# The first half's rows, normalised during batch 6 instead of batch 7, with the Gelu at the turn of the halves

**Profiler page.** One profiled execution on the slowest core, in us unless ns is written; L12 is line 12 of the kernel. 1 busy time (PEld: TensorE's weight loads), 2 busy tenths in 40 slices (PEclk: granted clock), 3 DMA queues, 4 the chain that ended last, 5 costly groups with the idle time before them and its releaser, 6 DMA issues.

```text
span 584.5 us, 18173 instructions
## 1 busy us (share of the span) xinstructions
PE 522.3 (89%) x7326; PEld 384.7 (66%) x7326; DVE 327.7 (56%) x739; ACT 296.5 (51%) x573; POOL 181.4 (31%) x246
## 2 busy tenths in 40 slices
PE   1968898999999999999999998999977978899996
PEld 1645666676667767667676676767555644589995
DVE  6574684676478377547837853773946573611100
ACT  4422555575675657557576664757526422133331
POOL 6133423433343261243235233323730010141112
PEclk9978999999999999999999998999967997999999
DMA  8559776745764864675386567129792590049500
GB/s 256 155 177 273 209 206 194 203 146 160 220 183 149 232 192 132 188 225 152 128 255 171 167 190 217 51 86 270 222 375 79 186 389 3 1 123 389 194 8 12
DMA packets 67403, 104.75 MB, mean 179 GB/s; under 512 B 7332, under 2 KB 46165, under 8 KB 67332
## 3 DMA queue, kind: packets, MB, share of 16 engines
q1 hardware_dynamic: 53220, 88.98, 49.6%
q10 hardware_dynamic: 13296, 13.12, 7.5%
q0 software_dynamic: 816, 1.58, 0.8%
HBM read 78.12 MB, written 25.59 MB: 177 GB/s over the span
## 4 chain that ended last, share of the span: by engine, by line
PE 70%; DVE 13%; ACT 4%; issue 4%; DMA 4%; SPq 3%; POOL 0%; DVEq 0%; ACTq 0%; POOLq 0%
PE bank L1428 13%; PE bank L1520 9%; PE bank L1501 9%; PE bank L1470 7%; PE bank L1441 6%; PE bank L792 6%; PE bank L810 5%; PE bank L1404 4%; DVE mx L1638 3%; PE bank L1444 3%; ACT prob L1325 2%; SPq L1159 2%; DMA x_sb<-in_x 2%; DVE res L1625 1%; PE bank L744 1%
## 5 line engine op out<-in xcount | busy, mean ns | idle before, releaser
L1638 DVE TENSOR_REDUCE mx<-bank 128x1 f32<-128x512 f32 x192 | 121.9, 683 | 29.7 <-PE bank L1470 28.9
L1325 ACT ACTIVATE prob<-bank 128x512 f32<-128x512 f32 (+1 forms) x208 | 113.8, 595 | 43.0 <-PE bank L1501 40.5
L1224 POOL TENSOR_TENSOR kp<-res,kp 128x512 bf16<-128x512 f32 x64 | 59.4, 928 | 157.3 <-DVE kp L1632 156.2
L1244 POOL TENSOR_TENSOR vaug<-res 128x256 f32<-128x256 f32 (+1 forms) x104 | 75.2, 735 | 78.4 <-ACT res L1334 77.8
L1428 PE MATMUL bank<-cxT_part,wk_part 128*128 128x512 f32 (+1 forms) x384 | 93.5, 382 | 2.9 <-DVE res L1625 2.9
L1334 ACT ACTIVATE res<-bank 128x512 f32<-128x512 f32 (+1 forms) x104 | 62.1, 597 | 60.1 <-PE bank L1444 48.1
L1441 PE MATMUL bank<-wkv_parts,cxT_part 128*128 128x512 f32 (+1 forms) x208 | 83.6, 433 | 2.0 <-DVE qtok L1697 2.0
L1501 PE MATMUL bank<-qst,kst 114*128 114x64 bf16 (+1 forms) x1664 | 73.7, 196 | 10.5 <-ACT prob L1325 7.7
L1501 PEld LDWEIGHTS bank<-qst,kst 114*128 114x128 bf16 (+1 forms) x1664 | 60.6, 101 | 25.0 <-ACT prob L1325 12.2
L1520 PE MATMUL bank<-prob,vaug 128*17 128x64 f32 (+1 forms) x3328 | 70.4, 225 | 4.7 <-issue 4.2
L1428 PEld LDWEIGHTS bank<-cxT_part,wk_part 128*128 128x128 f32 x384 | 63.1, 191 | 15.8 <-DVE res L1625 3.4
(11 more groups left out here) (205 smaller groups left out, 533.9 us busy)
## 6 DMA issues: line engine op xcount, KB each, us to landing
kst<-k_parts SPq DMA_DIRECT2D x192, 200.1 KB, 4.1
w_sb<-in_L_ffn_W SPq DMA_DIRECT2D x18, 1024.0 KB, 11.5
cx<-in_ctx ACTq DMA_DIRECT2D x24, 512.0 KB, 4.6
k_parts<-kp SPq DMA_DIRECT2D x48, 256.0 KB, 3.9
k_parts<-kp SPq DMA_DIRECT2D x48, 144.2 KB, 4.0
qst<-q_parts SPq DMA_DIRECT2D x6, 256.0 KB, 4.2
a_slots<-empty SPq DMA_DIRECT2D x1, 1419.0 KB, 16.1
x_slots<-empty SPq DMA_DIRECT2D x1, 1408.0 KB, 15.2
```

What stands on the lines that cost most here:

```text
L1224: pool.tensor_tensor(kp[2][:, g, c * CH * P:c * CH * P + w], res[:, k % RR, 0:w], kp[1][:, g, c * CH * P:c * CH * P + w], ALU.subtract).th ...
L1244: pool.tensor_tensor(vaug[0:r, t, :, 0:DH], res[0:r, t % RR, 0:D].rearrange("p (h d) -> p h d", d=DH), res[0:r, t % RR, D:2 * D].rearrange ...
L1325: act.activation(prob[0:rows_, n % RP, :], bkS[n % 2][0:rows_, :], ACT.Exp).then_inc(s_exp, 1)
L1638: dve.tensor_reduce(mx[:, g * NPJ + j, c:c + 1], bkX(n)[:, :], AX.X, ALU.max).then_inc(s_mx, 1)
```

**Old kernel.**

| what | us |
|---|---|
| median of 3 runs (range) | 583.9 (582.56 to 586.61) |
| the profiled execution: its own time / its span | 586.36 / 584.5 |
| share of the span: PE, DVE, ACT, POOL | 89%, 56%, 51%, 31% |
| granted TensorE clock, mean | 0.964 |

**Computes.**

```python
# layernorm of x first; then, for each of 8 batches:
Qp = Q @ Wq + bq;  Kp = K @ Wk + bk;  Vp = Kp @ Wv + bv          # K: (8, 1601, 256)
scores = einsum('bhqd,bhkd->bhqk', Qh, Kh) / math.sqrt(dh)       # 16 heads, dh = 16
Oh = Qh + einsum('bhqk,bhkd->bhqd', softmax(scores), Vh)
O = _layernorm(O, g0, b0)                                        # steps a0, a1
O = O + gelu(O @ Wo + bo)                                        # steps a2, a3, g
O = _layernorm(O, g1, b1);  x = x + O                            # steps b0, b1
x = x + _L0_attn_ref(_layernorm(x), ...)                         # steps b2, c0 to c6
x = x + _L0_ffn_ref(_layernorm(x), ...)                          # steps d0 to d3, then the experts
```

**Modification.** The steps a0 and a1 move from batch 7's value stretch into the second half of batch 6, after its score units 5 and 12; a2 and a3 move two units forward in batch 7's first half, to units 2 and 4; the Gelu moves from unit 9 to the last unit (12). So that a0 finds its rows, `early_outputs` moves ahead of the stacking of the first keys of batch 7, and GpSimd takes the power between the third parts of key units 6 and 7 instead of among the values.

```diff
-        CHAIN_VALUE = {9: "a0", 12: "a1"}
-        CHAIN_FIRST = {4: "a2", 6: "a3", 9: "g"}
+        CHAIN_BESIDE = {5: "a0", 12: "a1"}
+        CHAIN_FIRST = {2: "a2", 4: "a3", UG - 1: "g"}
         CHAIN_SECOND = {0: "b0", 4: "b1", 10: "b2"}
-        CHAIN_EARLY = [*CHAIN_VALUE.values(), *CHAIN_FIRST.values(), *CHAIN_SECOND.values()]
+        CHAIN_EARLY = [*CHAIN_BESIDE.values(), *CHAIN_FIRST.values(), *CHAIN_SECOND.values()]
...
         def batch_order(first, last=False):
-            value, half_ = value_order(), first_half(last)
+            beside, half_ = [] if first else second_half(True), first_half(last)
             if last:
-                value = with_chain(with_chain(value, "b", {9: CHAIN_VALUE[9]}), "p", {0: CHAIN_VALUE[12]})
+                beside = with_chain(beside, "s", {UG + n: step for n, step in CHAIN_BESIDE.items()})
                 half_ = with_chain(half_, "s", CHAIN_FIRST)
-            return ([] if first else second_half(True)) + value + half_
+            return beside + value_order() + half_
...
             write_keys(NB - 1, 0, False)
+            early_outputs(sp)
             stack_keys(NB - 1, 0, False)
             write_keys(NB - 1, 1, False)
-            early_outputs(sp)
             stack_keys(NB - 1, 1, False)
...
                 else:
-                    third_parts(i, range(NC + 1, NKP), False)
+                    third_parts(i, range(NC + 1, NC + 3), False)
+                    if last:
+                        pool_pow(pool, 2, tiles_of(0))
+                    third_parts(i, range(NC + 3, NKP), False)
                 for t in range(KT):
...
-                    if last and t == KT - 3:
-                        pool_pow(pool, 2, tiles_of(0))
```

**Effect.** The kernel now needs 1.5% less time.

The changed kernel took 576.38 us, the median of 4 runs (575.36 to 577.48), beside 585.25 us, also of 4 (582.56 to 587.57), for the kernel before: a ratio of 0.9849, 95% interval 0.9814 to 0.9884, or some 8.9 us. The profiled execution has a span of 573.5 us beside 584.5. Not all of these 11.0 us belong to the change: the two traces are 3.3 us apart already at the turn of batch 6's halves (387.99 beside 391.27 us), ahead of anything that the change moves, and 0.7 us come in the tail.

A forecast was written before the change was run, and what follows sets the result against it. The prediction took TensorE to bound the kernel, though waiting for other engines where the change acts. It summed 4 + 4 + 1.9 - 1 + 0.5, about 9.4 us, to a likeliest 574.5 us, range 571 to 580.5.

The forecast's parts named there:

- TensorE stands still for VectorE's a1, and the change takes that away (4 us): Turn into batch 7's first half: TensorE idles 3.41 us for VectorE; the first maxima come about 4 us earlier.
- Without that stop the clock should stay up: Batch 7's first half, at half rate from 427.5 to about 438: 4 us of that comes back.
- The Gelu's stop goes (1.9 us), the turn grows by 1.: Batch 7's first half: TensorE's 1.94 us wait goes; of ScalarE's 3.2 us about 1 lengthens the turn.
- The second half gives back 0.5 us.: Batch 7's second half: perhaps 0.5 us more comes back.
- Nothing counted for the value stretch and for the keys held back.: Batch 6: a0 holds last key unit back about 2 us; stacked keys wanted some 6 units into first half; nothing counted.

**Why the prediction was right in its time, and where its steps missed.**

The prediction said 574.5 us and the kernel took 576.4; the gain was some 8.9 us where 9.4 had been summed. The main cause of the gain is narrower than the prediction had it. In the kernel before, VectorE's a1 ran beside a GpSimd add of 2.35 us over 128 x 1024 elements; a multiplication of two elements for each partition took 3.10 us, at first beside GpSimd's last value adds and then beside this add, and ended as the add ended. TensorE waited 3.41 us for the maxima behind it, and its clock was at the half rate for some 9 us after that. With that one GpSimd instruction moved behind a later one, and a0, a1, a2, a3 and the Gelu left where they were, the kernel took 0.984 of the time before (0.978 to 0.990), as much as the whole change (0.985, 0.981 to 0.988). With both, the stretch from batch 6's last transposes to batch 7's took 46.11 us in the profiled execution, beside 45.49 with the change alone and 46.75 with the add alone moved, from 52.55: the two edits remove the same wait.

The sizes below are read from one profiled execution of each kernel. The half is the stretch from the first score unit of batch 7's first half to its last one.

Point by point:

- **TensorE stands still for VectorE's a1, and the change takes that away (4 us).** Right in what is removed: the stop, 3.41 us by TensorE's rows, is gone. The step that failed is the reading of a1's 5.8 us as VectorE's own work. The prediction saw the 3.10 us on one tiny multiplication and did not ask who held it. Without the GpSimd add beside it, a1 takes 423.60 - 420.31 = 3.29 us at the same place, and TensorE's stop there is 0.91 + 0.19 us. So most of the stop could be had without moving a1.
- **"Without that stop the clock should stay up", worth 4 us.** The size was right where the clock did stay up: with the add alone moved it was 1.00 through the half, and TensorE's busy time there fell from 17.56 to 13.57 us, by 3.99. In the changed kernel it fell to 14.56, by 3.00. The step failed in that execution: TensorE paused 0.69 us ahead of the first score unit, from about 420.5 to 424 us the matmuls ran at 1.2 GHz all the same, and the half has a granted clock of 0.88, not 1.00. Beside the changed kernel with the Gelu put back, whose work is the same up to there and whose clock stayed up, the fall cost 1.49 us. With the change and the add's move together it came too and cost 3.10. So of three kernels with the same TensorE work up to there two show the fall and one does not (nor does a fourth, with a2 and a3 put back): the order of the work does not settle it. What does is open.
- **The Gelu's stop goes (1.9 us), the turn grows by 1.** The stop went. The turn from the half's last score unit to the second half's third grew by 1.54 us, from 4.80 to 6.34. The table load counted for 0.61 of that: from the second half's first score unit to its third it is 1.91 us, and 1.30 before. A stop of 0.94 us in issuing the last maxima matmuls was not foreseen; it stands, with 0.57 to 1.58 us, in all four kernels with the Gelu at the turn and in none of the four with it at unit 9. No run says why; in the latter four TensorE waits 1.94 us for the Gelu just ahead of these matmuls, which could hide a stop of this size, but that is not shown. The Gelu moved alone gave 0.998 of the time (0.993 to 1.002), and the changed kernel with the Gelu put back 0.986 (0.981 to 0.992) of the time before: by the same stretch from batch 6's transposes to batch 7's its move alone is worth 52.55 - 51.34 = 1.21 us, and the times do not tell it from nothing.
- **The second half gives back 0.5 us.** It lost 0.68 (9.67 to 10.35): the clock was low there for longer, with a granted clock of 0.73 for 0.80.
- **Nothing counted for the value stretch and for the keys held back.** The value stretch gave 0.88 us. Some 0.55 of that is the missing wait of TensorE for the maxima's small steps, and the rest lies in eight maxima matmuls at its start (1.40 us, and 1.06 in the changed kernel), and is not the change's: with a0 and a1 at their old place and only the GpSimd add moved, these matmuls took 1.06 us too. a0 did hold the last key unit back, by about 1.5 us (399.84 - 398.06, against 401.60 - 401.35 before), and TensorE's rows show no wait for the stacked keys behind it. (The prediction had these keys wanted some 6 units into the half; by the kernel's code the first of them are wanted at its first maxima unit, and only the others six units on.)

In the half itself 8.40 us went: the two stops of 3.41 and 1.94 us, 0.05 of other waits and 3.00 of work at the better clock. Together 0.88 + 8.40 - 1.54 - 0.68 = 7.06 us from transposes to transposes. Against these the prediction's 9.4 us were too many: the stop was 0.6 smaller than its 4 us, the clock gave 1.0 less, the turn took 0.5 more, and the second half lost 0.68 where 0.5 had been counted as a gain; only the value stretch gave what had not been counted. The difference of the medians, 8.9 us, has an interval from 6.8 to 10.9, which holds both numbers. That it came so near to the sum is in part luck.

The Trainium skill, in "SBUF — State Buffer", section "Who interferes with whom", states that a VectorE instruction with two inputs in SBUF contends with a GpSimd instruction that reads SBUF. The traces agree: the multiplication of two SBUF tiles ended with the add (424.75 and 424.72 us). The same section of the Trainium skill states that the ports which the two share are an exclusive lock, and that the order of issue decides who blocks. Who was first the traces do not settle: by the profile's starts it was the multiplication (421.65 and 422.37 us), and yet it ended with the add. The Trainium skill states there, too, that a tensor_reduce never contends on trn2. The traces agree: in the changed kernel the first maxima of the half, a reduction from PSUM, ran beside the same add (418.32 to 420.66 us) in 1.29 us for two, as in the rest of the half.

**What to carry to other kernels.**

When a tiny VectorE instruction takes microseconds, look at GpSimd's timeline for a large one over SBUF that ends at the same moment, before moving the VectorE work: moving one GpSimd instruction, whose result is wanted only in the second half's b1, gave here nearly what a rearrangement of three engines gave (5.80 of 7.06 us). Cutting that instruction in pieces did not help (0.999 of the time before, 0.994 to 1.004); keeping it out of the stretch did. And a stop of TensorE ahead of a stretch is priced with the half rate that may follow it: here the kernel with 2.31 us more of waiting took 3.99 us longer for the same work behind it, much of it at the half rate.

**What the hardware showed that was not expected.**

- A VectorE multiplication of 128 x 2 elements took 0.16 us alone, 0.64 us beside GpSimd's value adds of 128 x 256, and 3.10 us where an add of 128 x 1024 came behind them; with that add in four, the two engines slowed each other: the adds took 3.20 instead of 2.35 us, and four steps of a1 were stretched by 0.3 to 0.9 us each.
- The same TensorE work, with the same pause of 0.69 us ahead of it, came with a fall of TensorE's clock in two kernels (0.88 and 0.79 granted in the half) and with none in a third (1.00).
- TensorE stopped for 0.57 to 1.58 us between the last eight maxima matmuls of the half in four kernels, with no wait that the profile shows.
